# Gate and up matmuls of the experts in two halves of 256 columns

## What was changed

The inner loop of the gate and up matmuls issues each of its matmuls twice, for columns 0 to 255 and 256 to 511 of the chunk, with the same weights and into the two halves of the same PSUM tile. Each issue has its own weight load. Only the first of the twelve matmuls of a tile carries the start flag.

```diff
                                 for j, (k, sw, sx) in enumerate(todo):
-                                    last = mm(gu[:, f % 2, a], w[sw][:, par, a, k, f * P:(f + 1) * P], x[sx][:, k],
-                                              start=(j == 0), stop=(j == len(todo) - 1))
+                                    for part in range(2):
+                                        cols = slice(part * CH // 2, (part + 1) * CH // 2)
+                                        last = mm(gu[:, f % 2, a, cols], w[sw][:, par, a, k, f * P:(f + 1) * P], x[sx][:, k, cols],
+                                                  start=(j == 0 and part == 0), stop=(j == len(todo) - 1), skip_group_check=True)
                             last.then_inc(gu_ready, 1)
```

## The program it belongs to

```python
cap = 1280                                        # per expert and choice
for k in range(2):
    ...
    disp = zeros((E, cap, D)).at[eid, pos_c].add(...)           # tokens of each expert
    gate = silu(einsum('ecd,efd->ecf', disp, wi_gate))          # D = 256, F = 1024, E = 8
    up = einsum('ecd,efd->ecf', disp, wi_up)
    expert_out = einsum('ecf,edf->ecd', gate * up, wo)
    tok_out = expert_out[eid, pos_c]
    out = out + where(valid, ew * tok_out, 0.0)
```

## Baseline

| | |
|---|---|
| time, median of 3 | 3682.65 us (3681.87 to 3687.23) |
| span of the profiled execution | 3681.2 us |
| PE busy | 3375.9 us, 92%, 20570 matmuls |
| PEld busy | 2006.1 us, 54%, 20570 loads |
| DVE busy | 2302.6 us, 63% |
| ACT busy | 1846.3 us, 50% |
| POOL busy | 710.6 us, 19% |
| mean granted clock of TensorE | 0.953 |

### One profiled run, no edit

One profiled execution on the slowest core, in us unless ns is written; L12 is line 12 of the kernel. 1 busy time (PEld: TensorE's weight loads), 2 busy tenths in 40 slices (PEclk: granted clock), 3 DMA queues, 4 the chain that ended last, 5 costly groups with the idle time before them and its releaser, 6 DMA issues. The chain is left out here.

```text
span 3681.2 us, 65173 instructions
## 1 busy us (share of the span) xinstructions
PE 3375.9 (92%) x20570; PEld 2006.1 (54%) x20570; DVE 2302.6 (63%) x4417; ACT 1846.3 (50%) x3838; POOL 710.6 (19%) x834
## 2 busy tenths in 40 slices
PE   6869999999999999999999559999999999999980
PEld 4543333333333333333333248888888888888870
DVE  5648888888788888888885683333333333333335
ACT  3534766766666766767677453333333333333320
POOL 0010111111111111111111011414232332424210
PEclk9987999999999999999999859999999999999995
DMA  6662111122111122111110511202111111201008
GB/s 217 195 190 60 50 41 37 54 60 59 48 49 34 49 59 60 47 57 30 45 59 13 217 46 30 69 24 70 46 47 47 47 51 42 72 25 48 29 18 365
DMA packets 93656, 257.94 MB, mean 70 GB/s; under 512 B 20224, under 2 KB 44800, under 8 KB 84736
## 3 DMA queue, kind: packets, MB, share of 16 engines
q1 hardware_dynamic: 75072, 202.17, 17.0%
q0 software_dynamic: 15360, 41.96, 3.6%
q10 hardware_dynamic: 2880, 9.44, 0.6%
HBM read 147.86 MB, written 104.86 MB: 69 GB/s over the span
## 5 line engine op out<-in xcount | busy, mean ns | idle before, releaser
L658 DVE TENSOR_REDUCE maxima<-fill 128x1 f32<-128x512 f32 (+3 forms) x2240 | 1387.4, 669 | 258.8 <-PE fill L725 144.3
L646 ACT ACTIVATE probs<-scores 128x512 f32<-128x512 f32 (+3 forms) x2560 | 1169.5, 541 | 597.5 <-PE scores L768 595.4
L725 PE MATMUL fill<-K,Q 96*128 96x512 bf16 (+3 forms) x2560 | 828.1, 359 | 25.6 <-POOL K L579 19.7
L768 PE MATMUL scores<-Q,K 99*128 99x512 bf16 (+3 forms) x2560 | 749.2, 351 | 37.3 <-ACT probs L646 18.7
L782 PE MATMUL acc<-probs,V 128*32 128x512 f32 (+3 forms) x5120 | 603.1, 543 | 0.4
L1336 DVE TENSOR_TENSOR X<-X,gu 128x512 f32<-128x512 f32 x320 | 220.1, 688 | 562.3 <-ACT X L1298 562.3
L1298 ACT ACTIVATE X<-gu 128x512 f32<-128x512 f32 x320 | 191.3, 598 | 655.6 <-PE gu L1381 655.6
L1381 PE MATMUL gu<-x_hi,w_lo 128*128 128x512 f32 x1280 | 506.5, 396 | 0.0
L1381 PE MATMUL gu<-x_hi,w_hi 128*128 128x512 f32 x1280 | 501.7, 392 | 4.5 <-issue 2.4
L1381 PE MATMUL gu<-x_lo,w_hi 128*128 128x512 f32 x1280 | 505.1, 395 | 0.4 <-issue 0.4
L725 PEld LDWEIGHTS fill<-K,Q 96*128 96x128 bf16 x2560 | 249.9, 98 | 417.9 <-DVE maxima L658 284.0
(11 more groups left out here) (164 smaller groups left out, 2895.7 us busy)
## 6 DMA issues: line engine op xcount, KB each, us to landing
vstore<-vst SPq DMA_DIRECT2D x16, 1024.0 KB, 4.0
V<-vstore SPq DMA_DIRECT2D x16, 1024.0 KB, 17.0
yrows<-zeros SPq DMA_DIRECT2D x16, 1024.0 KB, 4.1
y_again<-yrows SPq DMA_DIRECT2D x16, 1024.0 KB, 27.1
qparts<-parts SPq DMA_DIRECT2D x64, 192.0 KB, 2.7
kparts<-parts SPq DMA_DIRECT2D x64, 192.0 KB, 2.7
Q<-qparts SPq DMA_DIRECT2D x64, 192.0 KB
K<-kparts SPq DMA_DIRECT2D x64, 192.0 KB
```

What stands on the lines that cost most here:

```text
L646: nc.scalar.activation(probs[:, s % NP, h, c0:CH], scores[:, bank(s * QH + h, par, SB, NS * QH), c0:CH], ACT.Exp, scale=SCALE).then_inc(pr ...
L658: nc.vector.tensor_reduce(maxima[:, g, h:h + n, t4, part], fill[:, bank(i, par, FB, NU), 0:n * w].rearrange("p (h w) -> p h w", w=w), AXX, ...
L725: last = mm(fill[:, bank(i, par, FB, NU), at:at + w], Q[0:EPS_ROWS, par, g, h, t4 * P:(t4 + 1) * P], K[0:EPS_ROWS, par, part, h, 0:w], sta ...
L768: mm(scores[:, bank(n, par, SB, NS * QH), c0:CH], K[0:KROWS, par, kt // 4, h, kt % 4 * P:(kt % 4 + 1) * P], Q[0:KROWS, par, qc, h, c0:CH], ...
```

## Measured

The edit hardly moved the run time (-0.32%).

| | before | after |
|---|---|---|
| time, median of 18 executions each | 3682.88 us (3671.18 to 3693.47) | 3671.25 us (3667.15 to 3676.92) |
| ratio to before | | 0.9968, 95% interval 0.9958 to 0.9978 |
| span of the profiled execution | 3681.2 us | 3665.4 us |
| PE busy | 3375.9 us, 20570 matmuls | 3358.1 us, 24410 matmuls |
| PEld busy | 2006.1 us | 2154.9 us |

A forecast was written before the change was run, and what follows sets the result against it. The prediction took TensorE to bound the expert stage, the only place where the change acts. From 3682.7 us it took 7.3 us for the faster gu halves, giving 3675.4, stated as 3676 us, range 3668 to 3694.

The forecast's parts named there:

- What bounds the stage: Expert stage: TensorE busy 400.0 of 400 us, VectorE and ScalarE about a third; only TensorE's pace reaches the kernel's end.
- The price read from starts, not from durations: Gu matmuls: durations overlap, so starts give the price; durations as costs (2 x 280 - 396 ns) would add over 600 us.
- The term of the sum: Gu matmuls: two halves at yp's pace take 226.9 ns against 228.8; 1.9 ns x 3840 = 7.3 us less.
- may not come whole: Gu halves: the finer pace may be only partly reached, so 3676 us was said instead of 3675.4.
- The rival of a cost for every matmul: Expert stage: 15.5 ns paid per matmul, two halves 244.3 ns, kernel 60 us later at 3742 us; chance of slower 0.19.
- The rival of the surroundings: Gu matmuls: their pace belongs to their surroundings and stays; no change, 3682.7 us; chance of same 0.43.
- The extra load is hidden: Gu halves: the extra weight load is hidden even beneath 256 columns, as yp steps with new loads take 113.5 ns.

## Review

### Why the prediction was right, and what it left out

The forecast was 3676 us (3668 to 3694), with faster and no change about equally likely; the kernel went from 3682.88 to 3671.25 us, ratio 0.9968 (0.9958 to 0.9978). The range also held the time of no change at all, so the number alone says little for the mechanism; the steps from start to start do.

The main cause of the measured outcome: in the expert stage TensorE is never idle, and there a product streamed as one matmul of 512 columns takes 228.9 ns from start to start, as two of 256 columns 226.7 ns. 3840 x 2.2 ns are 8.4 us of the 11.6 us between the medians. Times without traces agree, but cannot single this term out: the 18 executions of each kernel side by side are 11.0 us apart in the mean, and all 58 of the kernel before average 3680.4 us where all 28 with halves, in either order, average 3671.4, 9.0 us less.

- *What bounds the stage.* The prediction said that only TensorE's pace counts there. Right: in 400 us of the stage TensorE is busy for 400.0 us before and after, and the busy times of VectorE (148 us) and ScalarE (140 us) did not move. Twice the instructions opened no wait: the idle time before the costliest group is 4.4 us for 4.5.
- *The price read from starts, not from durations.* The records of a gu matmul fell from 392 to 396 ns, by product, to 277 ns, and a second load of 188 ns came to it; added up, two matmuls for one would be a loss of over 600 us. (The prediction gave 396 ns where the row that it names has 392; nothing hung on it.) From start to start it is a small gain. Right, and the step that carried the forecast.
- *The term of the sum.* The prediction took 1.9 ns for a product, 7.3 us in all, from the output matmuls (yp), which had 256 columns already. It measured 2.2 ns and 8.4 us: the stretch of 95 steps of yp that it read holds a few slower ones at its start. Its allowance that the finer pace "may not come whole" was not needed; gu halves run at 113.3 ns, the pace of yp in undisturbed chunks.
- *The rival of a cost for every matmul.* If the 15.5 ns that a step takes beyond 512 columns at 2.4 GHz were paid for each matmul, the kernel would have ended near 3742 us. The excess is 6.6 ns at 256 columns, so it roughly goes with the columns. Page "TensorE: Matmul & The Clock Gate" of the Trainium skill, section "Back-to-back issue gap", gives the isolated warm step as N/2.4 plus 2.5 ns; an estimate by that rule has two halves cost 2.5 ns more than one whole, 9.6 us over the kernel. The measurement went the other way by 8.4 us and decides.
- *The rival of the surroundings.* That gu had its pace from what runs beside it would have meant no change. It falls: in the same surroundings its halves reached the pace of yp. Nor is it that the two halves of a product use the same weights in a row: with all products of the first half done before those of the second, the step was 113.4 ns, whether it repeated the weights or not, and the time 3671.07 us.
- *"The extra load is hidden".* Right, but its margin was not seen. With four parts of 128 columns the step stayed at 111.5 ns instead of falling to half, and the kernel took 4572.8 us; with 384 and 128 columns a product took 287 ns, and the kernel 3902.4 us. A gu step, each with its own load, averaged no less than 111.5 ns, and 256 columns just fill it. Whether the load or the narrow stream sets this floor was not separated; it is not a cost of every matmul, as one of 128 columns in bf16 took 60 ns with its load in the same kernel. The same page of the Trainium skill, section "LDWEIGHTS (loading the stationary operand)", gives a load P/1.2 ns, by estimate 107 ns for 128 columns; the 111.5 ns of the quarters lie near that, while the records of single loads last 188 ns.
- *What was left out.* The prediction gave no term to the scatter between executions, which is as large as the effect. TensorE has a second pace in whole parts of a chunk, where a part is all gu or all yp of it, about 4.5 ns more a matmul (117.8 for 113.3, 233.4 for 228.9 ns). The profiled execution of before had it in 20 parts, 8.4 us; another execution of the same kernel had it in the last part only and a span of 3670.5 instead of 3681.2 us. Such shares would explain that one comparison gave a ratio of 0.9968 and the reordered halves, at the same 3671 us, only 0.9986; but each run left one trace, so this is not shown. Of the 11.6 us between the medians, 8.4 are the change of pace; the other 3.2 lie within the scatter, as three groups of executions of the kernel before had medians of 3677.2, 3680.2 and 3682.9 us.
- *Clock.* This, too, had no term. After the pause for issue at the turn of the loop (2.4 us) the granted clock of the kernel before was 0.83 over 10 us, gu steps went up to 427 ns, 512 columns at the lower level of 1.2 GHz, and the chunk was 1.9 us longer. In the kernel after it stayed at 1.00. The pause does not tell the two apart: in another execution of the kernel before it was 2.27 us and the clock fell, in the kernel after 2.29 us and it did not. All three traces with 512 columns show the fall (1.9, 1.9 and 3.9 us, the last with small loads), and none of the three with halves does. So up to 2 us more may belong to the change, one event in each trace; no run isolates it.

Open: why 512 columns take 15.6 ns beyond the stream and 256 only 6.6. It does not go with the length of the load: with five of six loads cut to 64 columns the step of 512 was 228.3 ns and that of 256 remained at 113.3 ns. The excess is there only at the full clock: at 1.2 GHz the traces have steps of 427 ns for 512 columns and 213 ns for 256, which is the stream alone. What starts and ends the second pace is open too.

### What to carry to other kernels

Read the price of a matmul from start to start in a stretch where nothing else waits, at the width that the change will give it; added durations of pipelined matmuls and loads had even the sign wrong here. Splitting a wide matmul of this type was free or slightly better down to 256 columns and cost heavily as soon as one part had 128: find the shortest step that a matmul with its own load reaches, and keep every part above it. Where a gain is a few tenths of a per cent, profile the unchanged kernel twice before the difference of two profiles is given a cause.

### What the runs showed of the hardware

- A step of gu matmuls (4-byte type fp32r, 128 columns of weights, a load for each): 111.5 ns at 128 columns streamed, 113.3 at 256, 228.9 at 512, all at full granted clock. 384 and 128 in turn take 287 ns for the pair. At half the clock the steps are 213 ns at 128 columns, 213 at 256 and 427 at 512. A bf16 matmul of 128 columns took 60 ns to the next.
- Steps of 256 and 512 columns have a second pace, 4.5 ns more each (3.6 ns in gu with halves and small loads), that holds from one group of other matmuls to the next. Its share differs between executions (1 and 20 of 80 parts in two of the kernel before) and between kernels (38 of 80 parts with halves and small loads, whose eight executions all took 3683 us or more).
- Weight loads of 64 columns were recorded with 135 ns, those of 128 with 189 ns, and the pace of 256 or 512 columns streamed beside them did not follow.
- The granted clock can stay at half under unbroken work: with quarters TensorE was busy for all of 83.5 us at 0.50, which cost 39 us, where with halves or with 512 columns the clock had risen within 6 us of the same point.
